# GpSimd orders the weights by frequency during the images; mixing products of 32 columns, and a signed permutation at the turn

### Which function is being tuned?

```python
x = x + conv9x9_per_channel(edge_pad(_gn(x)), L0_conv_weight)
x_ft = jnp.fft.rfft2(_gn(x), norm='ortho')
w = weight_real + 1j * weight_imag                    # (32 in, 32 out, 32, 32)
out_modes = jnp.einsum('bixy,ioxy->boxy', x_ft[:, :, :32, :32], w)
x = x + jnp.fft.irfft2(pad(out_modes), s=(128, 128), norm='ortho')
```

### What does the change do?

GpSimd copies each image's share of the weights from a staging tile `wst` into `wall` in an order in which frequency comes first and the output channel last. The loads fill `wst` with all 128 partitions at once, one output channel and part each, and wait for the copy and the maximum of the share before. The mixing products have 32 columns for 64: real and imaginary weights are two products that accumulate, and the block-diagonal modes carry the complex structure in their columns, so the negated weights are gone. The turn is no longer one transpose of 128 columns for each output channel but two products of the 64 frequencies of the halves, one with the identity and one with a signed permutation, whose results land in the two halves of the partitions. The turn of a group is spread over four slots, and `o16` has two buffers for groups. In `fill` the negation of one of the four blocks is ScalarE's.

```diff
--- before.py
+++ after.py
@@ -72,11 +72,12 @@
     times = np.where(np.arange(MODES) == 0, 1, 2)
-    g = (np.stack([cos, -sin], 2) * times[:, None]).reshape(P, 2 * MODES).T
-    tables = [np.tile(g, (2, 1)), hinv[0], hinv[1]]
+    g = [np.tile((part * times).T, (2, 1)) for part in (cos, -sin)]
+    tables = [np.concatenate(g, 0), hinv[0], hinv[1]]
     highs = [t.astype(np.float16) for t in tables]
     lows = [(t - h).astype(np.float16) for t, h in zip(tables, highs)]
-    c16 = np.concatenate([np.eye(P, dtype=np.float16)] + highs + lows, 1).astype(np.float16)
+    swap = np.kron(np.array([[0, -1], [1, 0]]), np.eye(P // 2))
+    c16 = np.concatenate([np.eye(P), swap] + highs + lows, 1).astype(np.float16)
     return c32, c16, cb
@@ -136,7 +138,7 @@
         wall = sb("wall", [P, C * 2 * GK])
-        wraw = wall[:, :].rearrange("p (o r n) -> p o r n", o=C, r=2)
+        wturned = wall[:, :].rearrange("p (n r o) -> p n r o", r=2, o=C)
         NS = 8
@@ -171,6 +173,7 @@
         gturn = take([G // 2 * P])
+        wst = take([OW, 2, GK])
         general = tband.rearrange("p a c n -> p (a c n)")
@@ -192,12 +195,8 @@
-        w16 = [w16h[2 * n:2 * n + 2] for n in range(4)]
-        o16 = take([2, MODES, 2, C], F16)
+        w16 = take([NK, 2, KYC, 2, C], F16)
+        o16 = take([2, 2, MODES, C], F16)
         omode = take([B, C, 2, G, KQ], F16)
@@ -355,10 +356,12 @@
             def weights(b, e):
-                for q in range(KQ):
+                wait(sp, s_wc, b)
+                wait(sp, s_wp, b)
+                for o in range(OW):
                     for r, wd in enumerate((w_re, w_im)):
-                        src = wd[:, bass.ds(OW * b, OW), q * G:(q + 1) * G, :].rearrange("i o g k -> i o (g k)")
-                        sp.dma_start(wraw[q * C:(q + 1) * C, bass.ds(OW * b, OW), r, :], src).then_inc(s_w[e], 16)
+                        src = wd[:, bass.ds(OW * b + o, 1), :, :].rearrange("i one (q g) k -> q (i one) (g k)", q=KQ)
+                        sp.dma_start(wst[:, o, r, :], src).then_inc(s_w[e], 16)
             def step(p, e, j, fast):
@@ -387,8 +390,12 @@
             pool.memset(stats[:, :, :, :], 0.0).then_inc(s_const, 1)
-            with pool.Fori(0, B - 1) as b:
-                split(pool, b)
+            for b in range(B):
+                pool.wait_ge(s_w[b % 2], 16 * 2 * OW * (b // 2 + 1))
+                pool.tensor_copy(wturned[:, :, :, OW * b:OW * (b + 1)].rearrange("p n r o -> p o r n"),
+                                 wst[:, :, :, :]).then_inc(s_wc, 1)
+                if b:
+                    split(pool, b - 1)
             pool.wait_ge(s_x1, NQ * (B - 1))
@@ -542,41 +549,46 @@
             def mix(g, k):
                 m = NK * g + k
-                pe.wait_ge(s_xv, 2 * KQ * (m + 1))
-                pe.wait_ge(s_nh, m + 1)
-                pe.wait_ge(s_nl, m + 1)
+                pe.wait_ge(s_xv, XV * (m + 1))
+                pe.wait_ge(s_xa, (KQ - NEG) * (m + 1))
+                pe.wait_ge(s_wl, m + 1)
                 wait(pe, s_ol, m - 3)
...
                     terms = [(xp, wp, t) for xp, wp in ((0, 0), (1, 0), (0, 1)) for t in range(2)]
                     for i, (xp, wp, t) in enumerate(terms):
                         lhs = xdiag[:, k % 2, xp, y, 1 - t:3 - t, :, :].rearrange("p r q b -> p (r q b)")
-                        mm = pe.matmul(ps_mix[k][:, y * 2 * C:(y + 1) * 2 * C], lhs, w16[k][wp][:, y, t:t + 2, :],
+                        mm = pe.matmul(ps_mix[k][:, y * C:(y + 1) * C], lhs, w16[:, k, wp, y, t, :],
                                        start=i == 0, stop=i == len(terms) - 1)
                 mm.then_inc(s_mx, 1)
-            def turn(g):
+            def turn(g, h, i):
                 pe.wait_ge(s_ol, NK * g + NK)
-                for i in range(4):
-                    wait(pe, s_oa, 4 * (g - 1) + i + 1)
-                    for n in range(C // 4):
-                        o = i * (C // 4) + n
-                        mm = pe.transpose(ps_tr[i][:, n * P:(n + 1) * P],
-                                          o16[:, :, :, :, o].rearrange("p t y r -> p (t y r)"), ident16)
-                    mm.then_inc(s_ot, 1)
-            def mixes(g):
+                wait(pe, s_oa, 4 * g + i - 1)
+                for n in range(C // 4):
+                    o = i * (C // 4) + n
+                    for r in range(2):
+                        mm = pe.matmul(ps_tr[i % 2][r * 2 * MODES:(r + 1) * 2 * MODES, n * P:(n + 1) * P],
+                                       o16[:, h, :, :, o].rearrange("p t y -> p (t y)"), turns[r], start=True, stop=True)
+                mm.then_inc(s_ot, 1)
+            def mixes(g, h):
                 for k in range(NK):
                     mix(g, k)
-                    if k == 1 and exists(g - 1, G):
-                        turn(g - 1)
@@ -687,37 +700,40 @@
             def prepare(g, k):
...
                 wait(act, s_mx, m - 3)
-                src = wraw[:, :, :, bass.ds(g * MODES + k * KYC, KYC)].rearrange("p o r y -> p r y o")
-                act.activation(w16[k][0][:, :, 0:2, :].rearrange("p y r o -> p r y o"), src, ACT.Copy,
+                src = wturned[:, bass.ds(g * MODES + k * KYC, KYC), :, :].rearrange("p y r o -> p (y r o)")
+                act.activation(w16[:, k, 0, :, :, :].rearrange("p y r o -> p (y r o)"), src, ACT.Copy,
                                scale=wscale[:, 0:1]).then_inc(s_wh, 1)
             def negate(g, k):
                 m = NK * g + k
-                act.wait_ge(s_wl, 2 * m + 2)
-                act.activation(w16[k][1][:, :, 2, :], w16[k][1][:, :, 0, :], ACT.Copy, scale=-1.0).then_inc(s_nl, 1)
-            def high(g, k):
+                wait(act, s_mx, m - 1)
+                for q in range(NEG, KQ):
+                    src = modes[q * C:(q + 1) * C, g, k, :, :, 1, :].rearrange("p t y b -> p (t y) b")
+                    dst = xdiag[q * C:(q + 1) * C, k % 2, :, :, 0, q, :].rearrange("p t y b -> p (t y) b")
+                    act.activation(dst, src, ACT.Copy, scale=-1.0).then_inc(s_xa, 1)
+            def high(g, h, k):
                 m = NK * g + k
...
                 if k == 0:
-                    wait(act, s_ot, 4 * g)
-                act.copy(o16[:, 0, k * KYC:(k + 1) * KYC, :, :].rearrange("p y r o -> p (y r o)"),
-                         ps_mix[k][:, :]).then_inc(s_oh, 1)
+                    wait(act, s_ot, 4 * (g - 1))
+                act.copy(o16[:, h, 0, k * KYC:(k + 1) * KYC, :].rearrange("p y o -> p (y o)"),
+                         ps_mix[k][:, 0:KYC * C]).then_inc(s_oh, 1)
             def place(g, i):
...
                 act.copy(omode[:, :, i * 8:i * 8 + 8, :, g, :].rearrange("p b o r q -> p (o r) b q"),
-                         ps_tr[i].rearrange("p (n q b) -> p n b q", b=B, q=KQ)).then_inc(s_oa, 1)
+                         ps_tr[i % 2][:, :].rearrange("p (n q b) -> p n b q", b=B, q=KQ)).then_inc(s_oa, 1)
             def near(g, k, by):
                 return g + (k + by) // NK, (k + by) % NK
-            def group(g):
+            def group(g, h):
                 for k in range(NK):
...
                     if exists(m - 2, G * NK):
-                        high(*near(g, k, -2))
+                        high(near(g, k, -2)[0], h if k >= 2 else 1 - h, (k - 2) % NK)
                     if exists(m + 1, G * NK):
@@ -729,14 +745,18 @@
             prepare(0, 1)
+            act.wait_ge(s_ml, B)
+            act.wait_ge(s_d0, 1)
             negate(0, 0)
@@ -908,9 +928,8 @@
                 if exists(b, B) and j == WJ:
-                    dve.wait_ge(s_w[e], 16 * 2 * KQ * (p + 1))
-                    share = OW * 2 * GK
-                    dve.tensor_reduce(wpart[:, bass.ds(b, 1)], wall[:, bass.ds(b * share, share)], AX.X, ALU.max,
+                    dve.wait_ge(s_w[e], 16 * 2 * OW * (p + 1))
+                    dve.tensor_reduce(wpart[:, bass.ds(b, 1)], wst[:, :, :, :].rearrange("p o r n -> p (o r n)"), AX.X, ALU.max,
                                       apply_absolute_value=True).then_inc(s_wp, 1)
@@ -919,11 +938,11 @@
             def weights_low(g, k):
...
                 dve.wait_ge(s_wh, m + 1)
-                dve.tensor_scalar(w16[k][0][:, :, 2, :], w16[k][0][:, :, 0, :], -1.0, None, ALU.mult).then_inc(s_nh, 1)
-                for r in range(2):
-                    dve.scalar_tensor_tensor(
-                        w16[k][1][:, :, r, :], wraw[:, :, r, bass.ds(g * MODES + k * KYC, KYC)].rearrange("p o y -> p y o"),
-                        wscale[:, 0:1], w16[k][0][:, :, r, :], ALU.mult, ALU.subtract).then_inc(s_wl, 1)
+                dve.scalar_tensor_tensor(
+                    w16[:, k, 1, :, :, :].rearrange("p y r o -> p (y r o)"),
+                    wturned[:, bass.ds(g * MODES + k * KYC, KYC), :, :].rearrange("p y r o -> p (y r o)"),
+                    wscale[:, 0:1], w16[:, k, 0, :, :, :].rearrange("p y r o -> p (y r o)"), ALU.mult,
+                    ALU.subtract).then_inc(s_wl, 1)
             def fill(g, k):
```

(81 more changed lines are left out.)

### What does the profiler show before the change?

The page is one execution under the profiler, slowest core; times in us unless marked ns, Lnnn a source line. Parts: engine busy times, 40 slices in busy tenths (PEclk is TensorE's granted clock), DMA queues, the critical chain, the costliest instruction groups (busy, mean ns, idle before and its releaser), DMA issues.

```text
span 727.3 us, 17795 instructions
## 1 busy us (share of the span) xinstructions
PE 595.7 (82%) x5563; PEld 449.1 (62%) x5563; DVE 536.0 (74%) x1374; ACT 464.8 (64%) x968; POOL 179.6 (25%) x133
## 2 busy tenths in 40 slices
PE   5999999999999999999999366656659877777740
PEld 3687778777787778777787155645555533333320
DVE  5597888888888889788966699899957655555540
ACT  4877677777777678777777357777786544444430
POOL 0000233213330233113330500000005644444440
PEclk9999999999999999999999879898999999999985
DMA  9477776787768867778733100000007999999999
GB/s 249 108 209 199 212 202 182 198 213 211 192 188 217 214 178 205 196 204 213 194 112 102 34 2 3 0 0 0 0 1 107 196 197 197 197 197 197 197 197 162
DMA packets 178989, 110.67 MB, mean 152 GB/s; under 512 B 6537, under 2 KB 178825, under 8 KB 178953
## 3 DMA queue, kind: packets, MB, share of 16 engines
q1 hardware_dynamic: 145161, 76.68, 39.0%
q0 software_dynamic: 33792, 33.56, 29.1%
HBM read 43.10 MB, written 67.11 MB: 152 GB/s over the span
## 4 chain that ended last, share of the span: by engine, by line
PE 57%; DMA 19%; DVE 10%; ACT 5%; issue 5%; DVEq 1%; POOL 0%; SPq 0%; POOLq 0%; ACTq 0%
DMA out_dram<-wall 18%; PE bank L477 17%; PE bank L486 16%; PE bank L508 9%; PE bank L515 4%; PE bank L444 4%; DVE arena L934 3%; DVE arena L935 2%; ACT arena L629 2%; PE bank L597 2%; PE bank L565 1%; PE bank L554 1%; DVE arena L924 1%; PE bank L451 1%; DVE arena L940 1%
## 5 line engine op out<-in xcount | busy, mean ns | idle before, releaser
L644 ACT ACTIVATE arena<-bank,bias_x,norm 128x128 f32<-128x128 f32 x512 | 193.4, 463 | 77.1 <-PE bank L477 75.9
L477 PEld LDWEIGHTS bank<-arena 128*128 128x128 f32 x1024 | 125.0, 191 | 38.3 <-issue 37.3
L477 PE MATMUL bank<-arena 128*128 128x128 f32 x1024 | 140.7, 280 | 0.8 <-ACT arena L629 0.8
L486 PE MATMUL bank<-arena 128*128 128x128 f32 x1024 | 135.5, 275 | 0.9 <-ACT arena L644 0.8
L403 POOL DMA_DIRECT2D out_dram<-wall x64 | 82.3, 1286 | 214.7 <-DVE wall L984 205.4
L882 DVE TENSOR_TENSOR arena<-arena,bank 128x512 f32<-128x512 f32 x128 | 87.0, 679 | 55.1 <-PE bank L486 54.0
L486 PEld LDWEIGHTS bank<-arena 128*128 128x128 f32 x1024 | 124.6, 192 | 2.0 <-issue 1.0
L597 PE MATMUL bank<-wall,t 128*128 128x512 f16 x384 | 94.6, 383 | 36.7 <-DVE wall L978 36.7
L887 DVE BATCH_NORM_STATS2 stats<-arena 128x6 f32<-128x256 f32 x256 | 98.0, 424 | 4.4
L816 DVE BATCH_NORM_STATS2 stats<-arena 128x6 f32<-128x256 f32 x256 | 93.8, 416 | 0.5 <-DMA arena<-in_x_dram 0.3
L754 ACT ACTIVATE wall<-bank,wout 128x512 f32<-128x512 f32 x64 | 44.0, 688 | 77.0 <-DMA out_dram<-wall 75.2
(11 more groups left out here) (99 smaller groups left out, 749.2 us busy)
## 6 DMA issues: line engine op xcount, KB each, us to landing
arena<-in_x_dram SPq DMA_DIRECT2D x64, 512.0 KB, 4.6
out_dram<-arena SPq DMA_DIRECT2D x128, 256.0 KB, 2.5
out_dram<-wall POOLq DMA_DIRECT2D x64, 512.0 KB, 19.7
wall<-in_w_real_dram SPq DMA_DIRECT2D x64, 64.0 KB, 3.0
wall<-in_w_imag_dram SPq DMA_DIRECT2D x64, 64.0 KB, 2.8
tb<-in_tables_band_dram SPq DMA_DIRECT2D x1, 711.0 KB, 4.6
t<-in_tables_dram SPq DMA_DIRECT2D x1, 224.0 KB, 7.0
t<-in_tables_dram SPq DMA_DIRECT2D x1, 176.0 KB, 2.4
```

The source lines that it names most:

```text
L477: mm = pe.matmul(ps_1[j % 2][:, q * P:(q + 1) * P], xs[:, e, c, :], tband[:, 0, c, :], start=True, stop=True)
L486: mm = pe.matmul(ps_2[k][:, q * W:(q + 1) * W], v[:, k, q, :], tband[:, 1, Q * jk + q, :], start=True, stop=True)
L644: ac = act.activation(v[:, j % 2, q, :], ps_1[j % 2][:, q * P:(q + 1) * P], ACT.Identity, bias=bias_x[:, e, c:c + 1], scale=norm[:, e, 1, ...
```

### What were the times without the change?

| what | us |
|---|---|
| median of 3 runs | 731.88 (730.93 to 733.58) |
| the profiled execution | 729.06, its span 727.3 |
| images, 20 to 480 us (with mixing's first 64 us) | 460: TensorE busy 423.5, VectorE 380.8, ScalarE 328.9 |
| last stage, 540 to 727 us | 187: TensorE busy 123.5, VectorE 91.7, ScalarE 81.4, 180 GB/s |

### What did the forecast say?

Mixing slots were taken as bound by VectorE (2.75 us) or, at the low clock, TensorE (4.3 us), about 3.0 us on average. Sum: 731.9 - 28 (mixing) + 1 (GpSimd's copies) = 705 us, between 697 and 714.

### Did it help?

New time over old: 0.948, so faster.

The changed kernel takes 692.86 us (median of 4 runs, 691.72 to 695.99) against 731.4 us (730.24 to 733.58): a ratio of 0.948 with a 95% interval of 0.945 to 0.951, 38.5 us less. The profiled execution took 691.72 us with a span of 690.0 us, 37.3 us shorter than the span before. That is 12 us beyond the forecast of 705 us and outside its range.

What follows compares the result with a forecast made beforehand.

Steps and rivals of the forecast that it cites:

- About 2.65 us: VectorE's work in one mixing slot after the change: weight instruction 0.6 to 0.65, low part 0.4, copies and negations 1.6 us.
- ScalarE 2.4 us: ScalarE's work in one mixing slot with the placing: contiguous preparation of 0.6 us, halved copy out, one narrow negation replacing another.
- TensorE 2.5 to 2.6 us at 2.4 GHz: TensorE's work in a mixing slot at the high clock: products about 1.5 us, half-wide turn products some 1.0 us.
- Over 4 us at 1.2 GHz: TensorE's work in a mixing slot at the low clock, making such slots 4.3 us; mixing products took 2.67 us there before.
- a mean slot of 3.0 us: Average mixing slot: 2.75 us where VectorE paces, 4.3 us where the slow clock does.
- The share of low clock: Mixing's granted clock of 0.88 leaves about a quarter of the stage's time at the low level.
- 32 slots take 96 us for 124: The mixing stage's saving over all its slots: 28 us less.
- GpSimd's copies, 1 us: GpSimd's 16 reordering copies, a few us each, fit in its idle time in the images; 1 us allowed.
- the route to a slower time that the prediction named: In 16 images, GpSimd's strided copies or waiting weight loads hold up stores or VectorE: 40 us against 28, 744 us; slower 0.04.
- The edges stay: At mixing's edges, two placings and the last turn on ScalarE remain as before.

### Why the forecast of faster held and its size didn't

The main cause of the 38.5 us: VectorE paces the slots of mixing before and after, all but six of them before, and its work in a slot became shorter. There are 32 slots, each with four copies of the modes into their block-diagonal form (`fill`). From the first to the last of these copies it was 119.2 us before and 83.3 us after, 35.9 of the 37.3 us by which the two profiled spans differ. Three parts of the change were undone one at a time in the changed kernel, and the same stretch measured:

| undone | whole kernel, us | `fill`, first to last, us | part of the 35.9 us |
|---|---|---|---|
| nothing | 692.86 | 83.3 | |
| ordering of the weights (strided reads, two low instructions) | 709.97 | 98.4 | 15.1 |
| narrow results, no sign flip (512 elements taken out again and a flip of 256 put back, products of 64 columns) | 707.04 | 95.1 | 11.8 |
| one of `fill`'s four negations moved to ScalarE (all four on VectorE again) | 698.52 | 87.6 | 4.3 |

These sum to 31.2 us. The other 4.7 us match six long slots of the kernel before. From the first copy of one slot to the first copy of the next, 23 of its 31 distances are 3.65 to 3.70 us and the first two shorter, but six, each right after a turn of 32 transposes, are 4.25 to 4.87 us, 4.9 us more together. One of them, of 4.56 us, in the timeline of the kernel before:

```profile
499.19 0.27 DVE L934 COPY arena<-modes 32x512 f16 x1
...
499.97 2.47 PE L565 MATMUL bank<-t,arena 128*128 128x128 f16 x32
...
502.52 0.59 ACT L704 CAST arena<-bank 128x512 f16<-128x512 f32 x1 [1.37 <-PE bank L565]
...
503.14 0.69 DVE L940 TENSOR_TENSOR arena<-bank,arena 128x512 f16<-128x512 f32 x1 [0.81 <-ACT arena L704]
...
503.75 0.27 DVE L934 COPY arena<-modes 32x512 f16 x1
```

ScalarE's copy out of a group's first slot overwrites `o16`, which had one buffer, and so waits for the whole turn of the group before (`wait(act, s_ot, 4 * g)`). The trace has it wait 1.37 us for the turn, and VectorE 0.81 us for the copy. The changed kernel has two buffers of `o16` and a turn spread over four slots, and no slot of it is over 2.67 us. With the quarters of its turn done two at a time it took 692.92 us, the same. One buffer, or the whole turn at once, was not run in it, so that these two took the 4.7 us away is argued from the trace and the kernel, and their shares are open.

Point by point:

- "About 2.65 us" of VectorE in a slot: measured 2.66, or 2.64 on average with the first two. The parts were off by small amounts that cancel: low weights 0.67 us from start to start for 0.6 to 0.65, low part 0.33 for 0.4, copies and negations 1.67 for 1.6.
- "ScalarE 2.4 us": 0.37 + 0.41 + 0.72 + 0.99 = 2.49 us; it doesn't pace, as a kernel with less work on ScalarE and 0.14 us more on VectorE was 5.7 us slower.
- "TensorE 2.5 to 2.6 us at 2.4 GHz": 1.36 + 1.11 = 2.47 us.
- "Over 4 us at 1.2 GHz" (4.3 us) for TensorE's work in a slot, and from it a mean slot of 3.0 us: this step failed. It held that the 48 products are paced by their 128-wide weight loads whatever their columns, and so took for 32 columns the 2.67 us that 48 products of 64 columns had needed at the low level. The loads kept their shape, but the products took 1.46 us there, and a quarter of the turn 1.18 us for the 1.6 us that the 4.3 us leave to it. Together that is 2.64 us, and a slot stayed at 2.66 us. The share of low clock was foreseen (mean granted clock 0.85 in mixing, 0.88 before); its price in the changed kernel was near zero, where the sum had 0.36 us a slot, 11.5 us in 32 slots. With the weights left in their old order, the granted clock was 0.50 for 62 us without a break and the slots kept VectorE's 3.13 us.
- "32 slots take 96 us for 124": with 2.64 us a slot in its place the sum gives 693.4 us, next to the measured 692.86, but partly by luck. Its 124 us hold 4.8 us that lie outside the first and last copy, so it would save 39.5 us where 35.9 were measured. The 3.6 us between them came from elsewhere: 1 us allowed for the copies and not paid, mixing 1.1 us earlier, the last stage 1.5 us shorter, the edge before it 1.2 us longer, and 1.2 us by which the medians differ more than the profiled spans.
- "GpSimd's copies, 1 us": 16 copies of 2.0 us. The first `fill` began at 416.1 to 418.4 us in four profiles with the copies (a fifth, in which GpSimd also cleared a tile, had 418.8), at 417.2 us before, and at 419.8 us in the kernel with the weights in their old order, which has no copies: no cost can be seen. So the route to a slower time that the prediction named, 2.5 us in each of 16 images from stores or VectorE held up, did not occur.
- "The edges stay": from the last copy of `fill` to the last stage it was 9.5 for 8.3 us, 1.2 us more. The last six placings on ScalarE took 5.61 us in one row before; now they come in three pairs that wait for the turn (gaps of 0.42 and 0.38 us between them) and take 6.60 us.

The two levels in the changed kernel's own trace (start, length, engine, line; the granted clock is 0.50 at the first three and 1.00 at the last three):

```profile
430.48 1.46 PE L561 MATMUL banks<-arena 128*128 128x32 f16 x48 [1.20 <-DVE arena L953]
431.87 1.19 PE L572 MATMUL banks<-t,arena 128*64 128x128 f16 x16
433.14 1.46 PE L561 MATMUL banks<-arena 128*128 128x32 f16 x48
...
451.87 1.36 PE L561 MATMUL banks<-arena 128*128 128x32 f16 x48 [0.26 <-DVE arena L953]
453.16 1.11 PE L572 MATMUL banks<-t,arena 128*64 128x128 f16 x16
454.54 1.36 PE L561 MATMUL banks<-arena 128*128 128x32 f16 x48 [0.27 <-DVE arena L953]
```

From the start of one slot's products to the next, from 430.48 to 433.14 it is 2.66 us, from 451.87 to 454.54 it is 2.67 us. A product of 32 columns takes 30 ns at the low and 28 ns at the high level; one of 64 took 56 ns and 33 ns in the kernel before. The Trainium skill, TensorE: Matmul & The Clock Gate, section "Wait — 56ns, not 53.3ns?", gives the distance of products as columns over 1.2 GHz at the low level, as columns over 2.4 GHz and about 2.5 ns at the high level, and never under about 25 ns: an estimate from it is 27 and 25 ns for 32 columns, 53 and 29 ns for 64. The trace agrees within 5 ns. For the new width the page's figure would have priced the 48 products at the low level at 1.3 us (an estimate), where the prediction had put 2.67 us.

### What carries over to other kernels?

Find the engine whose busy time fills every window of a stage and sum its work per step by distances of starts, not by durations: here an instruction of 0.21 us cost 0.14 us. When a change alters the shape of an instruction, take its price at the low clock for the new shape, not that of the old one; here 48 products of 32 columns took 1.46 us for 1.36, those of 64 columns 2.67 us for 1.57. And a deeper clock dip costs nothing as long as TensorE's work in a step, at that clock, is no longer than the pacing engine's, here 2.64 us beside 2.66.

### What was unexpected of the hardware?

- The clock granted to TensorE came out differently with small changes of the mixing: with 64 columns the first products had 0.50 for about 5 us, and it was 1.00 from 426 to 500 us; in the changed kernel it stayed at 0.50 until about 436 us and dipped twice more; with 32 columns, strided weights and slots of 3.13 us it was 0.50 from 446 to 523 us. In all three TensorE had been idle for some 8 to 10 us before mixing's first product.
- The 16 products of a quarter of the turn, 128 columns on 64-wide weights with alternating output halves, took 1.18 us at a granted clock of 0.50 and 1.11 us at 1.00. By the same section of TensorE: Matmul & The Clock Gate in the Trainium skill one after the other would take 16 x 107 ns = 1.7 us at the low level (an estimate); the measurement, 74 ns each, decides. The Trainium skill, TensorEngine Tiling (Array Packing), section "Key Properties", says that tiles of the array can load and multiply in parallel, which would explain it; no run here isolates that.
- A cast on VectorE took 3.43 us while GpSimd cleared a tile, and 1.24 us without. GpSimd's clearing ended at 414.83 us, the cast at 415.93 us, so it ran for 1.10 us after that end, close to its own length; a two-input multiply that began during the clearing took its usual 0.69 us. The Trainium skill, SBUF — State Buffer, section "SBUF: two separate sides", tells of a port pair shared by the two engines that is held for a whole instruction; the trace of the cast agrees.
